# Expert rows gathered by quarters and turned by VectorE, four narrow jobs ahead of the pairs, side work moved

## What was changed

- The layer norm that feeds the experts writes its rows with the two 128-halves interleaved, so that each quarter of a stored row (64 numbers) holds 32 of each half; the transposes to `xn1T` read every second number.
- A slot is gathered by four indirect DMAs of a quarter row each, with a list of indices of its own for each quarter; block b of 32 partitions takes quarter b. `spread` makes these lists: 16 small products on TensorE and one more step on VectorE.
- `turned` on VectorE (transposes within 32x32 blocks) writes `xT` straight from the gathered rows; the transposes on TensorE and the copies on ScalarE go, for the jobs and the mixed slots.
- The order of jobs is four of one slot, 26 pairs, four of one slot. Jobs of one slot alternate between the two row buffers.
- Side tasks move: the turn of job n+1, the rotary tables and half of the stage fills come after unit 1, where TensorE does the second product of the job before.

```diff
@@ layer norm and its transposes
-                    o = e.transpose(bP[:, 0, k * P:(k + 1) * P], B[i % 2]["xn1"][:, k * P:(k + 1) * P], ident)
+                    o = e.transpose(bP[:, 0, k * P:(k + 1) * P], by_half(B[i % 2]["xn1"])[:, k], ident)
-                norm_apply(e, S, "3", i, d["ln3"], XO[i % RO][:], d["xn1"][:])
+                norm_apply(e, S, "3", i, d["ln3"], chunks(XO[i % RO][:], KC),
+                           by_half(d["xn1"]))
+    def by_half(xn):
+        return xn[:].rearrange("p (c k) -> p k c", k=KC)
@@ lists of indices
+    def spread(e):
+
+        e.wait_ge(V["slot"], 1)
+        for a in range(SPLIT):
+            for b in range(SPLIT):
+                o = e.matmul(pspread[BLOCK * b:BLOCK * b + BLOCK, a], ident[:, BLOCK * a:BLOCK * a + BLOCK],
+                             slot_token[:], start=True, stop=True)
+        o.then_inc(V["spread"], 1)
         for q in range(EARLY, NG + 1):
+            if q == FIRST_HOT + 4:
+                spread(e)
...
                 e.wait_ge(V["src"], 1)
-                ex_tensor(e, "first")
...
             if q == FIRST_HOT + 2:
                 weigh()
+                e.wait_ge(V["mm"], G)
+                e.tensor_scalar(slot_token[:], psrc[:, 0:SLOTS], float(T // 2), None, ALU.add).then_inc(V["slot"], 1)
                 owners()
             if q == FIRST_HOT + 3:
-                e.wait_ge(V["mm"], G)
-                e.tensor_scalar(source[:], psrc[:, 0:SLOTS], float(T // 2), None, ALU.add).then_inc(V["src"], 1)
+                e.wait_ge(V["spread"], 1)
+                e.tensor_scalar(source[:], pspread, float(SPLIT), K["quarter"], ALU.mult, ALU.add).then_inc(V["src"], 1)
@@ order of the jobs
+        LEAD = ONES // 2
+        ORDER = (*range(PAIRS, PAIRS + LEAD), *range(PAIRS), *range(PAIRS + LEAD, JOBS))
@@ gathers
+        quarters = xn1.rearrange("t (b n) -> (t b) n", n=KC * BLOCK)
+
+        def gather(e, rows_in, slot, done):
+
+            for a in range(SPLIT):
+                e.indirect_dma_start(rows_in[:, a * KC * BLOCK:(a + 1) * KC * BLOCK], None, quarters,
+                                     bass.IndirectOffsetOnAxis(ap=source[:, a, slot:slot + 1], axis=0)).then_inc(done, 16)
...
             for n in range(n0, n1):
...
-                if n >= 1:
-                    e.wait_ge(S["xTp"], n)
-                for q, i in enumerate(slots_of(n)):
-                    e.indirect_dma_start(xa[q][:], None, xn1, bass.IndirectOffsetOnAxis(
-                        ap=source[:, i:i + 1], axis=0)).then_inc(S[f"xa{q}"], 16)
+                if last_use(n) >= 0:
+                    e.wait_ge(S["xT"], last_use(n) + 1)
+                for q, i in zip(lane(n), slots_of(n)):
+                    gather(e, xa[q], i, S[f"xa{q}"])
+                for h in ticks_of(n):
+                    for m in mixed(h, 0):
                         if m >= 1:
+                            e.wait_ge(S["mxT"], m)
+                        gather(e, M["xa"], SLOTS + m, S["mxa"])
@@ the turn: TensorE and ScalarE before, VectorE after
+        def turned(e, dst, rows_in):
+
+            return e.transpose(dst.rearrange("p k (a i) -> p a k i", i=BLOCK),
+                               rows_in.rearrange("p (a i k) -> p a k i", k=KC, i=BLOCK))
+
         def rows_turned(e, n):
 
-            for q in range(width(n) // P):
-                e.wait_ge(S[f"xa{q}"], 16 * (n + 1))
+            for q in lane(n):
+                e.wait_ge(S[f"xa{q}"], 16 * SPLIT * uses(q, n + 1))
             if n >= 2:
-                e.wait_ge(S["yo"], n - 1)
-            for q in range(width(n) // P):
-                for k in range(KC):
-                    o = e.transpose(yb[q][:, C + k * P:C + (k + 1) * P], xa[q][:, k * P:(k + 1) * P], K["ident"])
-            o.then_inc(S["xTp"], 1)
+                e.wait_ge(S["h"], UNITS * (n - 1))
+            for x, q in enumerate(lane(n)):
+                o = turned(e, xT[n % 2][:, :, x * P:(x + 1) * P], xa[q][:])
+            o.then_inc(S["xT"], 1)
...
-        def rows_copied(e, n):
-            e.wait_ge(S["xTp"], n + 1)
-            for q in range(width(n) // P):
-                o = e.copy(xT[n % 2][:, :, q * P:(q + 1) * P], chunks(yb[q][:, C:2 * C], KC))
-            o.then_inc(S["xT"], 1)
@@ VectorE's list
             for m in range(AHEAD):
                 fetch(e, m, 1, "wb")
+            rows_turned(e, 0)
             for n in range(JOBS):
...
                     fetch(e, m + AHEAD, 1, "wb")
-                    for h in slots_of(n)[0:1] if u == 2 else slots_of(n)[1:2] if u == UNITS - 1 else ():
-                        mixed_gates(e, h)
-                        if n < PAIRS:
-                            fill(e, h + 1, range(SPLIT))
-                        tables_on_vector(e, h)
-                    if n >= PAIRS and u >= UNITS - SPLIT:
-                        fill(e, PAIRS + n + 1, (u - UNITS + SPLIT,))
+                    h = ticks_of(n)
+                    if u == 1:
+                        if n + 1 < JOBS:
+                            rows_turned(e, n + 1)
+                        fill(e, h[0], (2, 3))
+                        for t in h:
+                            tables_on_vector(e, t)
+                    if u == 2:
+                        mixed_gates(e, h[0])
+                        fill(e, h[0] + 1, (0, 1))
+                    if is_pair(n):
+                        if u == 3:
+                            fill(e, h[1], (2, 3))
+                        if u == UNITS - 1:
+                            mixed_gates(e, h[1])
+                            fill(e, h[1] + 1, (0, 1))
```

More of the change, by code:

```diff
@@ L115, in const_layout @@
         "slot": np.tile(np.arange(slots), (P, 1)),
+        "quarter": p[:, None] // BLOCK,
         "token": p[:, None] + P * np.arange(nt)[None, :] - T // 2,
@@ L164, in build @@
         logits, weight = sb("logits", [P, NT, E]), sb("weight", [P, 2, NT])
-        place, source = sb("place", [P, 2, NT], I32), sb("source", [P, SLOTS], I32)
+        place, source = sb("place", [P, 2, NT], I32), sb("source", [P, P // BLOCK, SLOTS], I32)
         expert = sb("expert", [P, PAIRS + ONES + MIXED * SPLIT], I32)
@@ L240, in local_and_route @@
     V = semaphores(nc, "sr", "xt0 xt1 xt2 ha hb hc ga gb gT y yo yst0 yst1 w2"
-                             " v e0 e1 x0 x1 pt eq hot token rows mm src")
+                             " v e0 e1 x0 x1 pt eq hot token rows mm slot spread src")
     lead = [nc.alloc_semaphore(f"lead{L}") for L in LANES]
@@ L267, in local_and_route @@
     bA, bB, bC, bR, pfx, ptot, psrc = bqv, bxk, bS[:, 0], bS[:, 1], bP[:, 0], bP[:, 1], bY
+    pspread = bY[:, P:P + SPLIT * SLOTS].rearrange("p (a n) -> p a n", a=SPLIT)
     with memory(nc, "sr") as (sb, ps):
@@ L285, in local_and_route @@
         hot = [{"r": sb(f"r_is{L}", [P, Q, P], F16), "s": sb(f"slot_is{L}", [P, Q, SLOTS], F16)} for L in range(3)]
-        token = sb("token", [P, Q])
+        token, slot_token = sb("token", [P, Q]), sb("slot_token", [P, SLOTS])
         flat = mask[:].rearrange("p e t -> p (e t)")
@@ L1001, in experts @@
     assert F % P == 64 and KF == UNITS
-    S = semaphores(nc, "ex", "xTp xT h si g y yo yst wa wb"
+    S = semaphores(nc, "ex", "xT h si g y yo yst wa wb"
                              " pos ang trnq trn hi mid lo ahead red cs cst"
-                             " mpad mxa mxTp mxT mst mread mh0 mh1 msi0 msi1 mg0 mg1 mgTp mgTa mgTb my myo myst")
+                             " mpad mxa mxT mst mread mh0 mh1 msi0 msi1 mg0 mg1 mgTp mgTa mgTb my myo myst")
     S |= {f"xa{L}": lead[L] for L in LANES}
@@ L1023, in experts, with is_pair, ticks_of @@
         trn, red, cs = (sb(n, [P, 2, C]) for n in ("trn", "red", "cs"))
+        LEAD = ONES // 2
+        ORDER = (*range(PAIRS, PAIRS + LEAD), *range(PAIRS), *range(PAIRS + LEAD, JOBS))
+        def is_pair(n):
+            return ORDER[n] < PAIRS
         def width(n):
-            return R if n < PAIRS else P
+            return R if is_pair(n) else P
         def slots_of(n):
-            return (2 * n, 2 * n + 1) if n < PAIRS else (PAIRS + n,)
+            return (2 * ORDER[n], 2 * ORDER[n] + 1) if is_pair(n) else (PAIRS + ORDER[n],)
+        def ticks_of(n):
+            first = sum(len(slots_of(j)) for j in range(n))
+            return tuple(range(first, first + len(slots_of(n))))
         def turn(h, first):
@@ L1044, in fill_of, with lane, uses, last_use @@
             return [(m, n) for n, part in enumerate(FILLS) for m in mixed(h, part)]
+        quarters = xn1.rearrange("t (b n) -> (t b) n", n=KC * BLOCK)
[3 more added lines that the diff above has]
+                                     bass.IndirectOffsetOnAxis(ap=source[:, a, slot:slot + 1], axis=0)).then_inc(done, 16)
+        def lane(n):
+            return (0, 1) if is_pair(n) else (n % 2,)
+        def uses(q, n):
+            return sum(q in lane(j) for j in range(n))
+        def last_use(n):
+            return max([j for j in range(n) if set(lane(j)) & set(lane(n))], default=-1)
```

(52 more changed lines are left out.)

## What the kernel has to compute

```python
x = x + layernorm(window_attention(layernorm(x)))
xt = layernorm(x)                                   # 4096 tokens of 256
scores = softmax(xt @ gate_w.T)                     # 8 experts
topk_w, topk_i = top_k(scores, 2)
for e in range(8):                                  # hidden width 704
    y += comb[:, e] * ((silu(xt @ w1[e]) * (xt @ w3[e])) @ w2[e])
x = x + layernorm(y + shared_swiglu(xt))
```

## Baseline

| what | value |
|---|---|
| time, median of 3 | 1389.83 us (1389.64 to 1390.41) |
| the profiled execution: its time, its span | 1390.61 us, 1388.8 us |
| PE busy | 1349.2 us, 97% |
| DVE busy | 926.1 us, 67% |
| ACT busy | 702.4 us, 51% |
| POOL busy | 571.9 us, 41% |
| share of PE in the chain that ended last | 91% |
| gathers into slot_xa (L1058): count, mean | 60, 1024 ns |
| weight copies into the ring, ACT and DVE (L1094): count each, mean | 204, 387 and 286 ns |
| mean granted TensorE clock | 0.993 |

### One profiled run, no edit

The page is one execution under the profiler, slowest core; times in us unless marked ns, Lnnn a source line. Parts: engine busy times, 40 slices in busy tenths (PEclk is TensorE's granted clock), DMA queues, the critical chain, the costliest instruction groups (busy, mean ns, idle before and its releaser), DMA issues.

```text
span 1388.8 us, 36608 instructions
## 1 busy us (share of the span) xinstructions
PE 1349.2 (97%) x12548; PEld 1132.0 (82%) x12548; DVE 926.1 (67%) x2284; ACT 702.4 (51%) x1886; POOL 571.9 (41%) x1080
## 2 busy tenths in 40 slices
PE   7999999999999999999999999999999999999995
PEld 6888888787887878787878789877888888888885
DVE  4888888486245464545455543366888888888764
ACT  4666666313444434443444454344566666666653
POOL 3566565314111111111111010655777777777443
PEclk9999999999999999999999999999999999999998
DMA  5443444253111111111111112441121112111000
GB/s 160 120 119 115 117 130 131 73 177 128 42 43 39 50 43 43 43 50 43 39 46 43 38 45 93 148 150 58 46 64 48 59 59 71 48 53 54 10 9 31
DMA packets 106743, 99.88 MB, mean 72 GB/s; under 512 B 14208, under 2 KB 97920, under 8 KB 106560
## 3 DMA queue, kind: packets, MB, share of 16 engines
q1 hardware_dynamic: 98944, 78.92, 18.4%
q0 software_dynamic: 6240, 17.05, 4.3%
q10 hardware_dynamic: 1376, 1.57, 0.3%
HBM read 63.68 MB, written 33.82 MB: 70 GB/s over the span
## 4 chain that ended last, share of the span: by engine, by line
PE 91%; DVE 3%; issue 2%; ACT 2%; POOL 1%; DVEq 0%; DMA 0%; ACTq 0%; POOLq 0%
PE wa_P L1224 10%; PE wa_Y L1236 6%; PE wa_qv L1224 6%; PE wa_Z L1236 5%; PE wa_xk L1224 4%; PE la_E L1726 4%; PE la_G L1599 3%; PE wa_Y L459 2%; PE la_E L1841 2%; PE wa_xk L510 2%; PE wa_S L1120 2%; PE wa_S L446 2%; PE wa_qv L519 2%; PE la_E L1731 2%; PE wa_qv L522 2%; PE la_O L1599 2%
## 5 line engine op out<-in xcount | busy, mean ns | idle before, releaser
L1058 POOL DMA_INDIRECT slot_xa<-xn,source x60 | 61.5, 1024 | 444.1 <-PE wa_Z L1210 358.2
L1094 ACT COPY lane_w<-w 128x256 f32 x204 | 78.9, 387 | 55.5 <-issue 53.1
L1224 PE MATMUL wa_P<-ex_xT,lane_w 128*128 128x256 f32 (+1 forms) x476 | 98.1, 358 | 0.1
L1224 PEld LDWEIGHTS wa_P<-ex_xT,lane_w 128*128 128x128 f32 x476 | 80.4, 190 | 11.8 <-issue 3.2
L1094 DVE COPY lane_w<-w 128x256 f32 x204 | 58.4, 286 | 45.4 <-issue 37.6
L1893 DVE TENSOR_TENSOR la_em<-la_E,consts 128x512 f32<-128x512 f32 x128 | 79.1, 681 | 4.2 <-PE la_E L1841 3.9
L2203 POOL DMA_INDIRECT la_a<-yg,place x64 | 65.3, 1020 | 37.9 <-issue 14.4
L1418 POOL TENSOR_TENSOR la_ln_rs<-la_ln_ve,consts 128x1 f32<-128x1 f32 x128 | 74.3, 581 | 10.7
L1268 ACT COPY ex_yo<-wa_Y 128x256 f32<-128x256 f32 x34 | 12.7, 372 | 125.1 <-PE wa_Z L1236 107.3
L1111 DVE COPY stage<-w 128x768 f32 (+1 forms) x96 | 50.6, 527 | 28.2 <-issue 27.5
L1414 POOL TENSOR_SCALAR la_ln_ve<-la_ln_mv 128x1 f32<-128x1 f32 x128 | 29.5, 230 | 96.1 <-DVE la_ln_mv L1407 89.7
(11 more groups left out here) (369 smaller groups left out, 3938.0 us busy)
## 6 DMA issues: line engine op xcount, KB each, us to landing
w<-in_w SPq DMA_DIRECT2D x32, 320.0 KB, 3.7
yg<-ex_yo SPq DMA_DIRECT2D x26, 256.0 KB, 2.1
w<-in_w SPq DMA_DIRECT2D x16, 384.0 KB, 4.3
wa_xa<-in_x SPq DMA_DIRECT2D x32, 128.0 KB, 2.1
x<-wa_xo SPq DMA_DIRECT2D x32, 128.0 KB, 1.7
xn<-wa_xn SPq DMA_DIRECT2D x32, 128.0 KB, 1.9
xn1T<-wa_x1T SPq DMA_DIRECT2D x32, 128.0 KB, 2.1
tables<-ex_cs SPq DMA_DIRECT2D x16, 256.0 KB, 2.0
```

The source lines that it names most:

```text
L1058: e.indirect_dma_start(xa[q][:], None, xn1, bass.IndirectOffsetOnAxis(ap=source[:, i:i + 1], axis=0)).then_inc(S[f"xa{q}"], 16)
L1094: (e.tensor_copy(dst, src) if k else e.copy(dst, src)).then_inc(S[done], 1)
L1224: o = e.matmul(hb[m % len(hb)][:, x * w:(x + 1) * w], lanes[:, m % RING, k, x * P:(x + 1) * P], xT[n % 2][:, k, 0:w], start=(k == 0), stop ...
```

## On the chip

Change in run time: +1.7%.

The kernel with the change takes 1412.65 us (median of 4, 1409.94 to 1418.72) against 1390.12 us before, a ratio of 1.0167 with a 95% interval of 1.0133 to 1.0201: slower by 22.5 us. The profiled execution is the longest of the four, 1418.72 us, with a span of 1416.9 us.

The account below looks back on a forecast made before the run. The prediction took TensorE to bound the expert stage. From 1389.8 us it took 15.5 us of removed work and added 4.5 us of new costs, giving 1378.8 us, stated as 1379 us with a range of 1373 to 1386 us.

Parts of the forecast that it names:

- TensorE bounds the expert stage, so what leaves its list leaves the time: Expert stage, 345 to 855 us: TensorE busy 507.39 of 510.00 us, so work removed from it saves time, 15.5 us together.
- 12.9 us of transposes for the slots: Expert stage, 60 slots: 120 transposes leave TensorE at 0.108 us each, saving 12.9 us.
- 1.3 us for the mixed ones: Expert stage, six mixed slots: 12 more transposes leave TensorE, saving 1.3 us.
- fewer switches between kinds of product: TensorE, expert stage: each turn removed ends one switch, up to 0.05 us on each of 34, saving 1.5 us.
- What VectorE takes on is free as long as it does not come late: Expert stage: VectorE, busy 258.80 of 510.00 us, takes added work at no cost unless it comes late.
- the moves of side work are worth nothing: Expert stage: side work was already hidden, so moving it neither gains nor costs time.
- The start comes 2.5 us later: Start of the experts: lists wait for `spread`, four gathers and a later turn delay the first unit perhaps 2.5 us.
- 1.5 us for the 16 products: TensorE, before the experts: 16 small products of `spread` add about 1.5 us.
- Strided reads could slow the transposes of the first stage: First stage, also bounded by TensorE: a smaller way to slower, given no size.
- Narrow first jobs cost 0.5 us: Start of the expert stage: narrow first jobs give less cover for weight copies, costing 0.5 us.
- the four narrow jobs only change places: Expert stage, job order: moving four narrow jobs to the front adds no time of its own.
- The strongest way to slower: Expert stage, pairs: gathers at 2.3 us make a round 18.4 us plus landing; 26 pairs lose 3.4 us each, about 1467 us.

## Review

### Why the prediction was wrong

The forecast was 1379 us (1373 to 1386), faster than the 1389.8 us of before; the kernel takes 1412.65 us, against 1390.12 us before: slower by 22.5 us.

**The main cause is where the fills of the mixed slots were put.** A fill copies the expert weights that TensorE's mixed products read. TensorE waited for the fills 18 times, 22.2 us, against 0.2 us before. With this part of the change made alone on the kernel before, the kernel took 1405.48 us, 15.7 us slower; with it alone undone, the changed kernel took 1396.43 us, 16.2 us less. Cutting a fill in two placed its second half behind the gate of unit 3 and a weight copy, so it ended too late for the mixed products that follow unit 5. The halves that were placed beside the output product made TensorE wait nowhere; the harm was done by the halves that did not fit there.

**The second cause, nearly as large, is the number of gathers.** With one gather of a whole row in place of four of a quarter, and nothing else changed, the kernel took 1399.02 us, 13.6 us less. (Its columns come in another order, so its output is not the reference's; the engines have the same work.) The intervals of this run and of the one with the fills undone overlap, so the order of the two causes rests on the fills having been tried alone on the kernel before; the gathers, the turns on VectorE and the new order of jobs were not tried alone there.

The steps of the prediction, in turn:

- *TensorE bounds the expert stage, so what leaves its list leaves the time.* Right for most of the work removed: 12.9 us of transposes for the slots and 1.3 us for the mixed ones. With fills in one piece, whole-row gathers and GpSimd asked for six jobs instead of four ahead, the turns still on VectorE, the kernel took 1382.09 us, 8.6 us faster than before, though TensorE still waited 5.6 us for fills. Its work in the expert stage was 14.8 us less, so that some 0.6 us are left for fewer switches between kinds of product, where the forecast had 1.5. (The forecast's parts, 12.9, 1.3 and 1.5, add up to 15.7 us and not to 15.5; this changes nothing.) The step fails at six mixed products whose fill had nothing to spare: there the transposes had covered the fill, and without them TensorE waited, 1.31 us in place of 0.20 in the case that was read, of which 0.66 us are the transposes and 0.43 us the turn that VectorE took over.
- *What VectorE takes on is free as long as it does not come late, and the moves of side work are worth nothing.* The condition is right, but the second half is the step that failed. It read "hidden" from VectorE's busy time, 258.80 of 510 us, and from TensorE's absence of waits. Neither tells how close each hidden piece ends to its deadline. In the place that was read, the fill ended at 504.35 for a product at 505.07; a gate and a copy of 1.0 us between its halves, and 0.43 us of transposes gone from TensorE, turned the 0.72 us to spare into a wait of 0.70 us. The term was put at nothing, and it measured 16 us.
- *The start comes 2.5 us later, plus 1.5 us for the 16 products.* Too much by 1.3 us: from the last products that sort the tokens to the first unit it took 2.7 us more (17.02 against 14.29 us), and 17.0 us in each of the five runs with part of the change undone. The 16 products took 0.67 us of it. The first unit came 3.6 us later, at 348.90 instead of 345.31, because the sorting was 0.9 us later too.
- *Strided reads could slow the transposes of the first stage.* They did, by little: in the first 260 us their 56 records took 286 ns each instead of 275, 0.6 us in all.
- *Narrow first jobs cost 0.5 us, and the four narrow jobs only change places.* Wrong: a narrow job lasts 7.5 to 7.8 us, and the eight gathers of the first pair need 10. VectorE waited 6.0 us for them and TensorE 3.5 us, with a clock dip behind it. Letting GpSimd ask for six jobs ahead gave 1409.25 us, 3.4 us less, with overlapping intervals. The wait moved on to the next turn, and VectorE still waited 17.3 us for rows. With whole-row gathers all these waits were gone, so the order of the jobs hurts only together with the quarters.
- *The strongest way to slower was a round of eight gathers longer than a pair.* The forecast took 1.52 us a gather from the first two of a trace; the others are 1.25 us apart. The round is 10 us, and a landing of 2.4 us, within the 17 us of a pair, so that priced path did not happen in general. But four gathers of a mixed slot lengthen the round, and short jobs shorten the time for it. So the gathers did cost 13.6 us, by smaller ways: TensorE's waits for gates (4.3 us), the dips behind them, a part of the longest fill wait (3.6 us in the changed kernel, 2.1 us in the run with whole rows), and 2.9 us behind the last store, which nobody reading the expert stage would have looked for.
- *Dips of the clock* were not in the sum. In the profiled execution the expert stage has four, behind waits of 2.1 to 3.6 us, some 1.7 us each. The spread of the four times, 1409.94 to 1418.72 us, is wider than before (1389.64 to 1391.11), and the longest execution has the lowest mean clock, 0.987 against 0.990 in the three others. That the dips make the spread was not tested.

In the two profiled executions the 28.1 us between the spans stand like this: 3.6 us by the first unit; 17.2 us from there to the first products of the next stage; 7.3 us behind. The 17.2 us are waits of 26.5 us, against 2.4 us before, and dips of 6.8 us, less 14.2 us of transposes, which makes 16.7, with 0.5 us not accounted for. Of the 7.3 us, 2.9 us are the stretch behind the last store, 2.3 us one wait for issue, and 1.7 us one dip more. The last two are not in every run and say nothing about the change.

### What to carry to other kernels

Where an engine works in order and several pieces of side work are hidden, note for each piece when it ends and when its reader starts; the smallest of these distances, not the engine's idle share, is what a move or an insertion may use up. Work that is taken from the reader's own engine uses it up as well. Before cutting one task in two, ask what stands between the halves in the list. Count transfers, not bytes, when rows are gathered in parts, and check the round against the shortest job and against the round that also carries other gathers.

### What the runs showed of the hardware

- An indirect gather of 128 rows held GpSimd for a median of 0.94 us at 256 bytes a row, and for 0.95 us (the kernel before) to 1.07 us (whole-row gathers alone) at 1,024 bytes; back to back they started 1.25 us apart. From issue to landing it took a median of 2.4 to 2.5 us at 256 bytes a row and 2.8 to 2.9 us at 1,024.
- 198 more indirect gathers in the middle of a kernel (264 against 66) went with 2.9 us more between the last store and the end of the span, 10.4 to 10.5 us in four traces against 7.4 to 7.5 us in four without them. The cause is open.
- A transpose within 32x32 blocks of 128x256 float32, with both sides strided, took VectorE 0.44 us.
- In a stage otherwise busy, waits of TensorE of 2.14, 2.17, 3.47 and 3.56 us in the changed kernel were each followed by a dip of the granted clock; with GpSimd asking for the rows of six jobs ahead one of 2.6 us was not, nor one of 2.7 us when the fills were also in one piece.
